# Second expert stage: up products with copied weights stationary, gate in the output copy, one tile shallower

## What was changed

The second expert stage gets functions of its own on TensorE, ScalarE and VectorE. VectorE copies an expert's 2 x 512 up weights into a buffer `Wt`, and the up product takes 128 x 128 blocks of them as the stationary operand, with the transposed rows moving, so that the activations come out turned and the second transposition and its copy are left out. The gate is no longer multiplied into the activation: VectorE copies the tile's gate column, and ScalarE's output copy scales by it. The stage runs one tile shallower: the up product of t+1 and the first transposition of t+2 are issued ahead of the down product of t, and the gather of tile t+2 waits for the first transposition and the metadata copy of tile t. No tiles beyond the last are worked on. The call of `moe(1)` becomes `moe1()` on the three engines.

```diff
@@ -204,6 +204,8 @@
         ter = carve(SCR, o, 2); o += 2
         pk = carve(SCR, o, TMAX // 2 - 1, parts=1); o += TMAX // 2
         lep = carve(SCR, o, E, E); o += E * E
+        gate = [carve(SCR, o + u, 1) for u in range(2)]; o += 2
+        Wt = [carve(SCR, 1536 + 1024 * u, 2, 512) for u in range(2)]
         assert o <= 16384
 
 
...
@@ -299,8 +301,8 @@
             sem("shared_up_full"), sem("shared_silu"), sem("shared_act"), sem("shared_down_full"),
             sem("shared_down_taken"))
 
-        names = ("ok", "id", "t1_full", "xt_ready", "up_full", "silu", "meta", "act", "t2_full", "at", "down_full", "y")
-        ML = [{k: sem(f"moe{n}_{k}") for k in names} for n in range(2)]
+        names = ("ok", "id", "t1_full", "xt_ready", "up_full", "silu", "meta", "act", "down_full", "y")
+        ML = [{k: sem(f"moe{n}_{k}") for k in names + (("gate", "w") if n else ("t2_full", "at"))} for n in range(2)]
         xin = [[sem(f"moe{n}_rows{u}_in") for u in range(2)] for n in range(2)]
         added = [[sem(f"moe{n}_added{u}") for u in range(2)] for n in range(2)]
         summed = sem("streams_summed")
...
@@ -490,6 +492,14 @@
                 load(0, 0)
                 load(1, 1)
                 between()
+                if n:
+                    pairs = sp.value_load(tab[0:1, 2 * TMAX:2 * TMAX + 1], min_val=8, max_val=TILES[1] // 2 + 1)
+                    with sp.Fori(0, pairs - 1) as i:
+                        for u in range(2):
+                            sp.wait_ge(m["t1_full"], i * 2 + (u + 2))
+                            sp.wait_ge(m["meta"], i * 2 + (u + 2))
+                            load(i * 2 + (u + 2), u)
+                    return
                 pairs = sp.value_load(tab[0:1, 2 * TMAX:2 * TMAX + 1], min_val=1, max_val=TILES[n] // 2 + 1)
                 sp.wait_ge(m["t1_full"], 1)
                 sp.wait_ge(m["meta"], 1)
...
@@ -670,7 +680,7 @@
 
             def moe(n):
                 m = ML[n]
-                pool.sem_inc(m["ok"], 2)
+                pool.sem_inc(m["ok"], 2 + n)
                 pool.wait_ge(acc_in[n], (16 if n else 4) * 16 + 32)
                 pool.wait_ge(tab_ready[n], 1)
 
...
@@ -678,7 +688,7 @@
 
                 def add(t, u):
                     pool.wait_ge(m["id"], t + 2)
-                    pool.wait_ge(m["y"], t + 3)
+                    pool.wait_ge(m["y"], t + (3 + n))
                     settle(pool, pool_settled)
                     settle(pool, pool_settled)
                     g.indirect_dma_start(
...
@@ -700,8 +710,14 @@
                 landed(pairs * 16, 0)
                 landed(pairs * 16, 1)
 
-                for k in ("act", "xt_ready", "meta", "at"):
-                    pool.wait_ge(m[k], pairs * 2 + 3)
+                if n:
+                    pool.wait_ge(m["act"], pairs * 2 + 2)
+                    pool.wait_ge(m["xt_ready"], pairs * 2)
+                    pool.wait_ge(m["meta"], pairs * 2 + 1)
+                    pool.wait_ge(m["gate"], pairs * 2 + 1)
+                else:
+                    for k in ("act", "xt_ready", "meta", "at"):
+                        pool.wait_ge(m[k], pairs * 2 + 3)
                 pool.sem_inc(moe_done[n], 1)
 
             def rope(p, n):
...
@@ -837,6 +853,42 @@
 
                         act.wait_ge(m["ok"], t + 1)
                         a.copy(yt[u], PS[:, 6 + u, 0:D]).then_inc(m["y"], 1)
+
+            def moe1():
+                m = ML[1]
+
+                def x_t(t, u):
+                    act.wait_ge(m["t1_full"], t + 2)
+                    need(act, m["up_full"], t - 1)
+                    a.copy(xTt[u], PS[:, u, 0:D].rearrange("p (k s) -> p k s", k=2)).then_inc(m["xt_ready"], 1)
+
+                def silu(t, u):
+                    act.wait_ge(m["up_full"], t + 1)
+                    act.wait_ge(m["act"], t + 1)
+                    a.activation(sg[u], PS[:, 2 + u, 0:D], ACT.Silu).then_inc(m["silu"], 1)
+
+                def y_out(t, u):
+                    act.wait_ge(m["gate"], t + 2)
+                    act.wait_ge(m["ok"], t + 2)
+                    act.wait_ge(m["down_full"], t + 3)
+                    a.activation(yt[u], PS[:, 6 + u, 0:D], ACT.Copy, scale=gate[u][:, 0:1]).then_inc(m["y"], 1)
+
+
+                act.sem_inc(m["y"], 3)
+                act.wait_ge(tab_ready[1], 1)
+                x_t(0, 0)
+                silu(0, 0)
+                x_t(1, 1)
+                pairs = act.value_load(tab[0:1, 2 * TMAX:2 * TMAX + 1], min_val=8, max_val=TILES[1] // 2 + 1)
+                with act.Fori(0, pairs - 1) as i:
+                    for u in range(2):
+                        t = i * 2 + u
+                        x_t(t + 2, u)
+                        silu(t + 1, 1 - u)
+                        y_out(t, u)
+                silu(pairs * 2 - 1, 1)
+                y_out(pairs * 2 - 2, 0)
+                y_out(pairs * 2 - 1, 1)
 
             def side_copy(b, k, dst, cols, waits=()):
                 act.wait_ge(side_full, side(b, k))
...
@@ -1137,6 +1189,55 @@
                                      start=(k == 0), stop=(k == 1))
                         ins.then_inc(m["down_full"], 1)
 
+            def moe1():
+                m = ML[1]
+
+                def t1(t, loads, u):
+                    pe.wait_ge(xin[1][u], loads)
+                    need(pe, m["xt_ready"], t - 1)
+                    for k in range(2):
+                        ins = tr(PS[:, u, k * P:(k + 1) * P], xt[u][:, k * P:(k + 1) * P], ident[:])
+                    ins.then_inc(m["t1_full"], 1)
+
+                def ups(t, u):
+
+                    pe.wait_ge(m["w"], t + 1)
+                    pe.wait_ge(m["xt_ready"], t + 1)
+                    pe.wait_ge(m["act"], t + 1)
+                    for c in range(4):
+                        for k in range(2):
+                            ins = mm(PS[:, 2 + u, c * P:(c + 1) * P], Wt[u][:, k, c * P:(c + 1) * P],
+                                     xTt[u][:, k, :], start=(k == 0), stop=(k == 1))
+                    ins.then_inc(m["up_full"], 1)
+
+                def down(t, u, e):
+                    pe.wait_ge(m["act"], t + 3)
+                    pe.wait_ge(m["y"], t + 2)
+                    for k in range(2):
+                        ins = mm(PS[:, 6 + u, 0:D], aTt[u][:, k, :],
+                                 W2[:, k, ds(e, 1), :].rearrange("p e j -> p (e j)"), start=(k == 0), stop=(k == 1))
+                    ins.then_inc(m["down_full"], 1)
+
+                pe.sem_inc(m["down_full"], 2)
+                pe.sem_inc(m["t1_full"], 1)
+                pe.wait_ge(tab_ready[1], 1)
+                t1(0, 16, 0)
+                ups(0, 0)
+                t1(1, 16, 1)
+                pe.wait_ge(w2_in, 32)
+                pairs = pe.value_load(tab[0:1, 2 * TMAX:2 * TMAX + 1], min_val=8, max_val=TILES[1] // 2 + 1)
+                with pe.Fori(0, pairs - 1) as i:
+                    e = packed(pe, i)
+                    for u in range(2):
+                        t = i * 2 + u
+                        t1(t + 2, i * 16 + 32, u)
+                        ups(t + 1, 1 - u)
+                        down(t, u, e[u])
+                e = packed(pe, pairs - 1)
+                ups(pairs * 2 - 1, 1)
+                down(pairs * 2 - 2, 0, e[0])
+                down(pairs * 2 - 1, 1, e[1])
+
             def side_turn(b, k, src, s, v, n):
                 pe.wait_ge(s, v)
 
...
@@ -1600,6 +1701,63 @@
 
                         dve.wait_ge(m["id"], t + 1)
                         gates(t + 3, i * 16 + 32 + 16 * u, 1 - u)
+
+            def moe1():
+                m = ML[1]
+
+                def gates(t, loads, u):
+                    dve.wait_ge(xin[1][u], loads)
+                    v.tensor_copy(meta[:, ds(t % 4 * META, E + 1)], xt[u][:, D:XCOLS]).then_inc(m["meta"], 1)
+
+                def act_of(t, u):
+                    dve.wait_ge(m["silu"], t + 1)
+                    dve.wait_ge(m["down_full"], t + 1)
+                    v.tensor_tensor(aTt[u].rearrange("p k s -> p (k s)"), sg[u], PS[:, 2 + u, D:2 * D], ALU.mult)\
+                        .then_inc(m["act"], 1)
+
+                def gate_of(t, u, e):
+                    dve.wait_ge(m["meta"], t + 2)
+                    dve.wait_ge(m["y"], t + 2)
+                    v.tensor_copy(gate[u], meta[:, ds(t % 4 * META + e, 1)]).then_inc(m["gate"], 1)
+
+                def token_of(t, u):
+                    dve.wait_ge(m["ok"], t + 2)
+                    v.tensor_copy(ids[u][:], meta[:, ds(t % 4 * META + E, 1)].bitcast(I32)).then_inc(m["id"], 1)
+
+                def weights_of(t, u, e):
+
+                    need(dve, m["up_full"], t - 1)
+                    v.tensor_copy(Wt[u], W13[:, :, ds(e, 1), :].rearrange("p k e j -> p k (e j)"))\
+                        .then_inc(m["w"], 1)
+
+                dve.sem_inc(m["act"], 2)
+                dve.sem_inc(m["id"], 1)
+                dve.sem_inc(m["meta"], 1)
+                dve.sem_inc(m["gate"], 1)
```

(26 more changed lines are left out.)

## What the kernel has to compute

```python
topv, topi = jax.lax.top_k(h @ wg, 4)             # E = 16 experts, 4 per token
gate = jax.nn.softmax(topv, -1)
weights = jnp.zeros_like(logits).at[bidx, sidx, topi].set(gate)
a = silu(einsum('bsd,edh->bseh', h, w1)) * einsum('bsd,edh->bseh', h, w3)   # d = h = 256
y = einsum('bseh,ehd->bsed', a, w2)
moe = einsum('bsed,bse->bsd', y, weights)
return x + moe
```

## The kernel as it stood

| what | value |
|---|---|
| time, median of 3 runs | 1343.15 us (1339.6 to 1349.35) |
| profiled execution: its own time, span | 1346.67 us, 1345.1 us |
| TensorE busy over the span | 1172.8 us (87%) |
| second expert stage, first up product of the loop to the last down product | 1096.54 to about 1319.5 us |
| TensorE busy, granted clock, in each 25 us from 1100 to 1300 | 25.00 us, 1.00 |
| VectorE, ScalarE, GpSimd busy in 1200 to 1225 us | 9.10, 8.93, 12.38 us |
| VectorE in this stage: gated product L1569, second copy L1577 | 480 ns, 425 ns |
| VectorE: token copy L1599, metadata copy L1563, mean ns | 149, 179 |
| VectorE, 1024 float32 columns elsewhere: L1390 (from PSUM), L1394 (reduce) | 1220, 1209 ns |
| GpSimd, issue of the indirect addition L684 | 1553 ns |

### One profiled run, no edit

The page is one execution under the profiler, slowest core; times in us unless marked ns, Lnnn a source line. Parts: engine busy times, 40 slices in busy tenths (PEclk is TensorE's granted clock), DMA queues, the critical chain, the costliest instruction groups (busy, mean ns, idle before and its releaser), DMA issues.

```text
span 1345.1 us, 26620 instructions
## 1 busy us (share of the span) xinstructions
PE 1172.8 (87%) x6112; PEld 788.8 (59%) x6113; DVE 802.3 (60%) x2724; ACT 477.6 (36%) x1701; POOL 693.3 (52%) x615
## 2 busy tenths in 40 slices
PE   4998898699949977999999999999988369999992
PEld 2444555466624446777777777777765235555551
DVE  5998544234468984567777777777775213333332
ACT  3000221233310002655555556655555023333331
POOL 5773324155555724546666666666654315454441
PEclk9999789799969977999999999999998679999996
DMA  8447014466693304112222222222224335555557
GB/s 273 109 139 232 34 65 122 108 100 97 97 301 117 117 1 122 44 44 60 68 68 60 60 60 64 64 60 63 62 64 149 85 62 88 86 87 87 90 87 213
DMA packets 115846, 131.37 MB, mean 98 GB/s; under 512 B 14176, under 2 KB 101344, under 8 KB 115552
## 3 DMA queue, kind: packets, MB, share of 16 engines
q1 hardware_dynamic: 93152, 100.60, 26.0%
q0 software_dynamic: 21216, 28.93, 13.2%
q10 hardware_dynamic: 1440, 1.40, 0.5%
HBM read 65.75 MB, written 48.34 MB: 85 GB/s over the span
## 4 chain that ended last, share of the span: by engine, by line
PE 81%; DMA 5%; issue 5%; DVE 4%; SPq 2%; POOL 1%; ACT 1%; POOLq 0%; DVEq 0%; ACTq 0%
PE PS L1099 15%; PE PS L1169 11%; PE PS L966 8%; PE PS L1214 8%; PE PS L1135 7%; PE PS L1181 5%; PE PS L1203 5%; PE PS L1191 4%; PE PS L965 4%; PE PS L1066 3%; PE PS L1163 2%; PE PS L1091 2%; PE PS L1108 2%; PE PS L1054 2%; DMA SCR<-stream 1%
## 5 line engine op out<-in xcount | busy, mean ns | idle before, releaser
L684 POOL DMA_INDIRECT stream<-SCR,row_tokens x114 | 177.1, 1553 | 215.0 <-ACT SCR L839 202.7
L1099 PE MATMUL PS<-WREG,SCR 128*128 x472 | 211.8, 572 | 8.6 <-ACT SCR L816 4.5
L852 ACT ACTIVATE SCR<-SCR 128x128 f32<-128x128 f32 x512 | 198.1, 389 | 14.6 <-DVE SCR L1634 14.6
L721 POOL TENSOR_TENSOR SCR<-SCR 128x512 f32<-128x512 f32 x128 | 133.8, 1064 | 94.9 <-DVE SCR L1646 94.6
L1169 PEld LDWEIGHTS PS<-SCR,WREG 128*128 128x128 f32 x1280 | 155.1, 197 | 37.2 <-issue 30.9
L1169 PE MATMUL PS<-SCR,WREG 128*128 128x128 f32 x1280 | 164.6, 284 | 3.8 <-DVE SCR L1624 2.8
L667 POOL DMA_INDIRECT rows_by_expert<-SCR,POS x96 | 95.2, 992 | 126.1 <-DVE POS L1454 92.1
L1577 DVE COPY SCR<-PS 128x256 f32<-128x256 f32 (+1 forms) x116 | 49.1, 423 | 176.8 <-PE PS L1108 176.8
L1099 PEld LDWEIGHTS PS<-WREG,SCR 128*128 128x128 f32 x472 | 82.3, 194 | 83.4 <-issue 66.9
L1214 PE MATMUL PS<-WOR,SCR 128*128 128x256 f32 x512 | 117.5, 383 | 0.0
L1135 PE MATMUL PS<-WREG,SCR 128*128 (+1 forms) x456 | 117.3, 380 | 0.0
(11 more groups left out here) (178 smaller groups left out, 1982.4 us busy)
## 6 DMA issues: line engine op xcount, KB each, us to landing
SCR<-SCR SPq DMA_DIRECT2D x320, 64.0 KB, 2.0
SCR<-rows_by_expert SPq DMA_DIRECT2D x120, 136.5 KB, 2.1
WREG<-in_w SPq DMA_DIRECT2D x32, 256.0 KB, 3.0
WREG<-in_gu SPq DMA_DIRECT2D x16, 352.0 KB
stream<-zrow SPq DMA_DIRECT2D x2, 2176.0 KB, 12.2
WOR<-toeplitz SPq DMA_DIRECT2D x32, 128.0 KB, 2.1
X<-stream SPq DMA_DIRECT2D x8, 512.0 KB, 7.2
SCR<-stream SPq DMA_DIRECT2D x8, 512.0 KB, 8.1
```

What stands on the lines that cost most here:

```text
L684: g.indirect_dma_start(out=acc[n][u][:, :], out_offset=bass.IndirectOffsetOnAxis(ap=ids[u][:], axis=0), in_=yt[u], in_offset=None, compute ...
L721: g.tensor_tensor(s, s, rinv[i % 2][:, par, :].unsqueeze(2).to_broadcast([P, 4, P]), ALU.mult)\
L852: ins = a.activation(s, s, ACT.Exp, bias=nbias[i % 2][:, par, q:q + 1], scale=-1.0, accum_out=rs[i % 2][:, par, q:q + 1])
L1099: ins = mm(PS[:, 2 + u, 0:2 * inter], xTt[u][:, k, :], up[:, k, ds(e, 1), :].rearrange("p e j -> p (e j)"), start=(k == 0), stop=(k == 1))
```

## A guess before measuring

The prediction took the gather's buffer ring, 3.35 us a tile, as the bound: 19 us more in the loop less 8 gives +11, raised to +14 for risk, so 1357 us, range 1337 to 1375.

## Measured

The edit cost 0.67% of the run time.

The kernel after takes 1354.36 us (median of 20 runs, 1348.62 to 1362.68) against 1345.15 us before in the same comparison: a ratio of 1.0067, with an interval of 1.0051 to 1.0083. It is about 9 us slower.

The account below looks back on a forecast made before the run.

Parts of the forecast that it names:

- The ring sets the pace: Second expert stage: the gather for tile t+2, waiting behind tile t's metadata copy, sets 6.7 us for two tiles, 3.35 each.
- The cost in the loop: Over the second expert stage's 70 loop tiles, the slower pace adds 70 x 0.27 = 19 us.
- What prologue and end give back: Around the loop, the prologue loses one cold up product and the end two dummy ones, saving some 8 us.
- The added risk: Weight copies on VectorE, 1.1 to 1.25 us, fit the slack unless GpSimd's issues delay them; this moved +11 to +14 us.
- TensorE alone: Second expert stage: sixteen narrow up passes at about 1.9 us against 1.71, dropped transposition returning 0.2; about 3.0 us a tile.
- strongest other side: Gather lands before TensorE's transposition; TensorE stays the bound at 3.0 us a tile, 1330 us; faster by over 1% got 0.15.
- The likeliest case: Whole kernel slower by over 1%, chance 0.52, against 0.33 for within 1% and 0.15 for faster by over 1%.

## Looking back

### Why the prediction was right, and where its terms were off

The main cause of the slowdown is a ring, a chain of steps that closes on itself, through the one gather that fills each of the two row buffers. In the changed kernel the gather of tile t+2 is issued only after VectorE's metadata copy of tile t, and that copy stands behind the activation product of tile t-1. The chain of waits closes over it: 6.58 us for two tiles, of which 2.13 us are the gather and 1.00 us SyncE's table read and issue, while TensorE, without a gap before, is idle for 16 of 190 us. Two different links of it were shortened, and both gave time back: with only the metadata copy put ahead of the product the kernel went from 0.67% slower than before to level (ratio 0.9991), with only the table read put ahead of the waits likewise (0.9999), and with both to 0.9908 (1327.48 us against 1339.19 before). Neither of these touches TensorE's work or the weight copy.

Point by point:

- **The ring sets the pace.** Predicted 6.7 us for two tiles, measured 6.58 us in one pair and 2 x 3.285 = 6.57 on the mean. The step held. VectorE's three operations (product, token copy, metadata copy) were put at 0.8 us and took 0.63, as the product without the gate takes 0.42 us and not 0.48, and as the token and metadata copies start before the previous one's recorded end. SyncE's read and issue were put at 0.92 us, and 1.2 on alternate tiles, and took 1.00. The gather was put at 2.1 us and took 2.13. The page "DMA: Bandwidth & Descriptors" of the Trainium skill, section "Anatomy of one DMA — SWDGE (gpsimd) path", gives transfers of the GpSimd path a fixed part of about 2.0 us and the bytes over 436 GB/s on top; an estimate by that page for 136.5 KB is 2.3 us. SyncE and not GpSimd issues these gathers, but their 2.0 to 2.6 us, median 2.2, are near it.
- **The cost in the loop: mis-sized.** It was put at 70 x 0.27 = 19 us, from 3.35 - 3.07, which is 0.28. The base of 3.07 us was a single tile of the kernel before; the next one took 3.12 us and the mean of the loop before is 3.10. A tile of the kernel after took 3.285 us and not 3.35. Measured: 70 x (3.285 - 3.10) = 13 us.
- **What prologue and end give back: mis-sized.** With one up product less ahead of the loop and no tiles worked on in vain behind it, 8 us were to come back. The stage as a whole grew by 7.6 us in the profiles, so beside 13 us in the loop about 5.5 us came back; this is the difference of the two and was not measured by itself.
- **The added risk.** Some 3 us were put on top in case GpSimd's issues held up the weight copies. There is no such delay: the weight copy took 0.69 us throughout, and with 64 of its 1024 columns left a tile took 3.275 us instead of 3.285. The copy itself had been put at 1.1 to 1.25 us, from rows of 1024 columns that multiply two inputs, one of them in PSUM, or reduce. Those rows were the wrong kind: this one is a one-input copy within SBUF. The page "VectorE: DVE Perf Modes" of the Trainium skill, section "The perf-mode tier table (the rule you actually need)", gives float32 copies in SBUF twice the rate of two-input operations. Here 0.69 us stands against 1.22 us for the two-input product, a factor of 1.8, which is near it.
- **TensorE alone.** Put at about 3.0 us a tile, with the sixteen narrow up passes at 1.9 us against 1.71 for the four wide ones. In the kernel with both shortenings, where nothing waits, the transpositions follow at 2.87 us, 0.2 us less than the 3.10 of before: the narrow passes take 1.79 to 1.82 us and the wide ones 1.71 to 1.82, so that they are hardly dearer. The prediction's strongest other side was that the gather lands in time, TensorE stays the bound and the time is 1330 us. That did not come about in the change as made; the kernel with both shortenings comes near it (ratio 0.9908, or 1333 us on the 1345.15 of before).
- **The sum.** 1357 us was given, 1354.36 measured; the difference to before was put at +14 us and is +9 by the medians, +7.6 by the stage in the two profiles. The likeliest case was slower by over 1%; it is slower by 0.67%, because the loop term was 6 us too large and the risk of 3 us did not occur, of which a smaller return at the ends took back some 2.5 us. That the time itself came within 3 us is in part luck: these errors partly cancel, and the forecast stood on a time before of 1343.15 us, where the comparison has 1345.15.

What the runs left open: either shortening alone brought a tile only to 3.10 us, and in each of these two kernels the gathers landed later (median 2.3 us with the metadata copy ahead, 2.5 with the table read ahead, against 2.2 in the changed kernel). With the table read ahead that accounts for the tile: 6.58 - 0.70 + 0.3 = 6.2 us for two. With the metadata copy ahead the chain shows a longer ring, through the pair's register work and the weight copy, that closes over four tiles: 12.66 us in the stretch looked at, or 3.17 a tile, with a gather of 3.26 us in it. The landing goes with the time since GpSimd last began an indirect addition. In the kernel with the metadata copy ahead, the 16 gathers issued 1.5 to 2 us after one landed in 2.73 us on the mean, and the 25 issued 0.5 to 1 us after one in 2.17; in the changed kernel all but 4 of 58 are issued 2.5 us or more after one, and those landed in 2.15 us on the mean. This is read from the traces alone: no run moved the one without the other, so that the additions' transfers are the cause is not shown. More row buffers instead of a shorter ring were not tried either.

### What to carry to other kernels

When a stage is made shallower, add up the ring of each buffer: from the instruction that frees it, through the issue and landing of the refill and its use, back to that instruction, and compare it with the engine's own time for as many tiles as there are buffers. A load that TensorE never waited for at one depth set the pace here one tile shallower, although TensorE's own work got shorter (2.87 us a tile against 3.10). Put the operation that frees a buffer ahead of those that wait for something, and read addresses ahead of the wait and not behind it: here the two together were worth 21 us. What the earlier operation then stands behind counts too: put ahead of the product, the metadata copy came to wait for register work and a weight copy.

### What had not been expected of the hardware

- Sixteen 128-column float32 passes with sixteen weight loads took 1.79 to 1.82 us from the up product's start to the down product's; the four 512-column passes of before took 1.71 to 1.82 us to the next transposition. The 0.2 us a tile that TensorE gained fits the dropped transposition, which kept TensorE for 0.22 us (1311.89 to 1312.11 in the trace before); no run put it back alone.
- SyncE needs 1.00 us from the metadata copy to the gather's issue, with its table read behind the wait, and 0.30 us with the read ahead of it.
- TensorE's gaps of up to 0.7 us in each pair left the granted clock at 1.00 in the stretch from 1110 to 1300 us.
